# The last 64 of 256 columns of du x B on GpSimd, B and C rows spread by broadcasting transfers, mask through TensorE

**Profile.** One profiled execution on the slowest core, in us unless ns is written; L12 is line 12 of the kernel. 1 busy time (PEld: TensorE's weight loads), 2 busy tenths in 40 slices (PEclk: granted clock), 3 DMA queues, 4 the chain that ended last, 5 costly groups with the idle time before them and its releaser, 6 DMA issues.

```text
span 195.6 us, 2792 instructions; the slowest of 8 cores (191.3 to 195.6 us)
## 1 busy us (share of the span) xinstructions
PE 164.2 (84%) x905; PEld 97.2 (50%) x905; DVE 138.9 (71%) x290; ACT 108.3 (55%) x282; POOL 78.7 (40%) x77
## 2 busy tenths in 40 slices
PE   7689475799798659999785988789989999789992
PEld 2268351235454425554442944256456796345940
DVE  4757999999999999976797249766972006346445
ACT  3149996955976448897658077104826440139200
POOL 1117236749977665673532019702342000018010
PEclk9979889699999996999999699789999999999999
DMA  5899950000000000021003000000000000000000
GB/s 79 224 325 336 313 205 3 2 0 8 16 16 15 12 0 3 0 65 44 0 2 96 15 0 0 3 0 0 2 0 3 0 0 3 0 0 3 0 0 15
DMA packets 6894, 8.85 MB, mean 45 GB/s; under 512 B 2912, under 2 KB 5728, under 8 KB 6624
## 3 DMA queue, kind: packets, MB, share of 16 engines
q1 hardware_dynamic: 6880, 8.68, 15.2%
HBM read 7.24 MB, written 0.07 MB: 37 GB/s over the span
## 4 chain that ended last, share of the span: by engine, by line
PE 36%; DVE 21%; issue 18%; ACT 13%; POOL 8%; DMA 2%; POOLq 0%; DVEq 0%; SPq 0%; ACTq 0%
PE ps L1417 34%; DVE hst L746 6%; POOL hc L504 3%; ACT ps L1174 3%; DMA x_res<-x 2%; ACT att L1316 2%; DVE xn L610 1%; PE ps L1425 1%; ACT hst L1304 1%; DVE relu_u L880 1%; DVE att L372 1%; POOL rstd L417 1%; POOL att L355 1%; DVE dbu L756 1%; DVE hc L975 1%
## 5 line engine op out<-in xcount | busy, mean ns | idle before, releaser
L504 POOL TENSOR_TENSOR hc<-hst,cbc 128x1024 f32<-128x1024 f32 x14 | 33.0, 2360 | 18.4 <-DVE hst L746 18.4
L1417 PE MATMUL ps<-hc,w_first 128*128 128x512 f32 x64 | 33.5, 652 | 2.6 <-POOL hc L504 2.6
L1174 ACT ACTIVATE ps<-delta,acol 128x256 f32<-128x256 f32 x64 | 27.2, 472 | 7.0 <-DVE hst L746 6.9
L417 POOL TENSOR_TENSOR rstd<-veps,mhalf 128x2 f32<-128x2 f32 x10 | 7.1, 713 | 56.8 <-DVE veps L605 56.8
L746 DVE TENSOR_TENSOR_SCAN hst<-ps,hst,dbu 128x512 f32<-128x512 f32 x16 | 20.2, 1275 | 1.1 <-ACT ps L1174 1.1
L731 DVE TENSOR_TENSOR dbu<-du,ps 128x1024 f32<-128x1024 f32 x16 | 19.4, 1218 | 1.4
L746 DVE TENSOR_TENSOR_SCAN hst<-ps,dbu 128x512 f32<-128x512 f32 x16 | 19.1, 1212 | 0.0
L1417 PE MATMUL ps<-parts 128*128 128x512 bf16 x63 | 17.7, 419 | 1.2 <-DVE parts L618 1.2
L1417 PEld LDWEIGHTS ps<-hc,w_first 128*128 128x128 f32 x64 | 11.7, 200 | 13.9 <-issue 9.3
L1417 PE MATMUL ps<-parts,pickb 128*128 128x256 bf16 x64 | 11.0, 281 | 7.6 <-ACT cbc L1187 7.5
L1417 PEld LDWEIGHTS ps<-parts,pickb 128*128 128x128 bf16 x64 | 5.8, 102 | 14.1 <-ACT cbc L1187 9.5
(11 more groups left out here) (229 smaller groups left out, 350.7 us busy)
## 6 DMA issues: line engine op xcount, KB each, us to landing
w_soft<-pack_soft SPq DMA_DIRECT2D x1, 2060.0 KB, 16.7
w_xatt<-pack_xatt SPq DMA_DIRECT2D x1, 1041.0 KB, 11.9
q_slots<-qparts SPq DMA_DIRECT2D x16, 64.0 KB, 2.6
w_linatt<-pack_linatt SPq DMA_DIRECT2D x1, 897.0 KB, 19.5
w_moe<-pack_moe SPq DMA_DIRECT2D x1, 588.0 KB, 18.0
w_moe<-pack_moe SPq DMA_DIRECT2D x1, 580.0 KB, 19.7
w_mixer<-pack_mixer SPq DMA_DIRECT2D x1, 552.0 KB, 7.8
w_inner<-pack_inner SPq DMA_DIRECT2D x1, 512.0 KB, 6.0
```

The costliest lines, as they stand in the source:

```text
L417: nc.gpsimd.tensor_tensor(rstd[:, b, :], veps[:, b, :], mhalf[:, :], ALU.pow).then_inc(s["rstd_ready"], 1)
L504: nc.gpsimd.tensor_tensor(hc[:, p % 2], hst[:, 2 * i:2 * i + 2], cbc[:, p % 2].rearrange("p k (o t) -> p k o t", o=1) .to_broadcast([P, 2, ...
L1174: ins = a.activation(ps[:, DA_BANK[k], dh * S + dh:(dh + 1) * S], delta[:, b, dh, dh:S], ACT.Exp, scale=acol[:, dh, n:n + 1])
L1417: return nc.tensor.matmul(out, lhsT, rhs, start=start, stop=stop, **kw)
```

**Starting point.**

| | before |
|---|---|
| time, median of 3 runs | 198.52 us (198.01 to 198.94) |
| the profiled execution's own time | 197.34 us |
| its span (slowest core) | 195.6 us |
| busy share: PE, DVE, ACT, POOL | 84%, 71%, 55%, 40% |

**Reference program.**

```python
# layer 0: scan over 256 steps, 256 inner channels, 16 states
delta = jax.nn.softplus(dt_raw @ W_dt.T + b_dt)
deltaA = jnp.exp(delta[..., None] * A)
deltaB_u = delta[..., None] * B_ssm[:, :, None, :] * x_conv[..., None]

def step(h, inp):
    dA, dBu, c = inp
    h = dA * h + dBu
    y = jnp.einsum('bds,bs->bd', h, c)
    return (h, y)
y = ys.transpose(1, 0, 2) + x_conv * D
y = y * jax.nn.silu(z)
return y @ W_out.T

# layer 1: attention with SiLU
scores = jnp.einsum('bhqd,bhkd->bhqk', q, k) * SCALE
scores = jnp.where(mask == 0, NEG_INF, scores)
attn = jax.nn.silu(scores)
out = jnp.einsum('bhqk,bhkd->bhqd', attn, v)
```

**Modification.**

- GpSimd multiplies the last 64 of each 256 columns of du x B for pairs 2 to 15 (`share`); VectorE's `enter` does the first 192 of these pairs, all 256 of pairs 0 and 1.
- ScalarE copies the 32 B and C rows of a half to SBUF, a transfer stores them to DRAM, and transfers read them back spread over 128 partitions: two full C rows a pair, and the last 64 columns of two B rows. TensorE's spreading of C and ScalarE's copies of it go; those of B stay.
- The mask is a term of 0 or -1e9 that TensorE adds to the scores through an identity matmul in bf16. The multiplications of the weights by the mask go. GpSimd makes the terms in the loop (pairs 9 and 11) instead of the whole mask in the prologue.
- The last 32 keys lie in the same buffer as the others, and their scores take 4 matmuls of 32 rows a group instead of 2 of 64.
- The gate of z of the second half moves from the prologue to pair 9 (matmul, copy) and behind the loop (SiLU); the edge addition moves behind the pair's second scan; five of the nine pairs that hold a unit of layer 4's preparation move by one (11 to 15 become 10 to 14); weight loads are issued between the row transfers.

```diff
+POOL_SHARES = tuple(range(2, 16))
+SHARE = 64
+WHOLE = S - SHARE
-SOFT_AT = (5, 6, 7, 8, 11, 12, 13, 14, 15)
+SOFT_AT = (5, 6, 7, 8, 10, 11, 12, 13, 14)
...
-        def mask_unit(n, i, eng, ops):
-            part = weights[n % 3][:, 2 * i:2 * i + heads, :]
-            ops.tensor_tensor(part, part, keep[:, i // 2, b:b + 1, :].to_broadcast([P, heads, S]),
-                              ALU.mult).then_inc(s["xm_ready%d" % (i == 1)], 1)
...
+            def spread_b(p):
+                if n >= C_BUFS:
+                    sp.wait_ge(s["share_ready"], n - C_BUFS + 1)
+                sp.dma_start(bbc[:, n % C_BUFS], c_dram[b, 2 * i:2 * i + 2, WHOLE:S].rearrange("(o k) t -> o k t", o=1)
+                             .to_broadcast([P, 2, SHARE])).then_inc(s["b_ready%d" % (n % C_BUFS)], 16)
+            def spread_c(p):
+                if p >= C_BUFS:
+                    sp.wait_ge(s["hc_ready"], p - C_BUFS + 1)
+                sp.dma_start(cbc[:, p % C_BUFS].rearrange("p k t -> p (k t)"),
+                             c_dram[b, NS + 2 * i:NS + 2 * i + 2].rearrange("(o k) t -> o (k t)", o=1)
+                             .to_broadcast([P, 2 * S])).then_inc(s["c_ready%d" % (p % C_BUFS)], 16)
+                if p + 1 in POOL_SHARES and p + 1 != PAIRS:
+                    spread_b(p + 1)
...
-            nc.gpsimd.tensor_scalar(keep[:, :, :, :], mask_i[:, :, :, :], 0.0, 0.0, ALU.is_equal,
-                                    ALU.is_equal).then_inc(s["keep_ready"], 1)
+            def mask_terms(b):
+                nc.gpsimd.tensor_scalar(masked[:, :, b, :], mask_i[:, :, b, :], 0.0, MASKED_SCORE, ALU.is_equal,
+                                        ALU.mult).then_inc(s["masked_ready"], 1)
...
+            def share(p):
+                pool.wait_ge(s["du_ready"], b + 1)
+                pool.wait_ge(s["h_ready"], 2 * (p - 1))
+                pool.wait_ge(s["b_ready%d" % (n % C_BUFS)], 16 * (n // C_BUFS + 1))
+                nc.gpsimd.tensor_tensor(dbu[:, p % 2, :, :, WHOLE:S], du[:, b, :, WHOLE:S]
+                                        .rearrange("p (o a) t -> p o a t", o=1).to_broadcast([P, 2, DH, SHARE]),
+                                        bbc[:, n % C_BUFS].rearrange("p k (o t) -> p k o t", o=1)
+                                        .to_broadcast([P, 2, DH, SHARE]), ALU.mult).then_inc(s["share_ready"], 1)
...
             for p in range(NB * PAIRS - 1):
+                if p + 2 in POOL_SHARES:
+                    share(p + 2)
                 weigh(p)
+                if p == PAIRS + 1:
+                    mask_terms(0)
+                if p == PAIRS + 3:
+                    mask_terms(1)
...
-            mask_unit(0, 1, pool, nc.gpsimd)
             norm(1, 1)
-            for g in range(1, G):
-                mask_unit(g, 1, pool, nc.gpsimd)
...
+                n = WHOLE if p in POOL_SHARES else S
+                v.tensor_tensor(dbu[:, p % 2, :, :, 0:n], du[:, b, :, 0:n].rearrange("p (o a) t -> p o a t", o=1)
...
+                if p in POOL_SHARES:
+                    dve.wait_ge(s["share_ready"], POOL_SHARES.index(p) + 1)
                 dve.wait_ge(s["da_ready"], 2 * p + k + 1)
...
                 scan(p, 0)
-                if PAIRS <= p + 1 < NB * PAIRS:
-                    add_edges(p + 1)
...
                 scan(p, 1)
+                if PAIRS <= p + 1 < NB * PAIRS:
+                    add_edges(p + 1)
...
+            def rows_copied(b):
+                a.copy(c_rows[:, :], ps[0:32, BC_BANK[b], 0:S]).then_inc(s["rows_copied"], 1)
...
-            def rows_c(p):
-                a.copy(cbc[:, p % 2].rearrange("p k t -> p (k t)"), ps[:, C_BANK, :]).then_inc(s["c_ready"], 1)
...
+                    mm(ps[:, bank, 0:n * S].rearrange("p (j t) -> p j t", j=n), identb[:, :],
+                       masked[:, i // 2, b:b + 1, :].to_broadcast([P, n, S]), stop=False, skip_group_check=True)
...
-                            ins = mm(ps[64 * k:64 * k + 64, bank, 0:S], kz_last[:, hp].rearrange("p j k -> p (j k)"),
-                                     q_slots[:, b, hp, :], skip_group_check=True)
+                            for j in range(2):
+                                at = 64 * k + 32 * j
+                                ins = mm(ps[at:at + 32, bank, 0:S], kz[:, j, hp, P:KPAD], q_slots[:, b, hp, :],
+                                         start=False, skip_group_check=True)
```

More of the change, by code:

```diff
@@ L54 @@
 LARGEST_LOG = 81.8
+MASKED_SCORE = -1e9
 WARM_START, WARM_ROWS, WARM_COPY, WARM_NORM, WARM_GATHER = 10, 1, 2, 9, 4
@@ L85 @@
 B_BANK = (0, 6)
-C_BANK = 1
+C_BUFS = 3
+POOL_SHARES = tuple(range(2, 16))
+SHARE = 64
+WHOLE = S - SHARE
 DA_BANK = (2, 3)
@@ L182, in build @@
         valid = sb("valid_tile", [P, TILES])
-        keep = sb("keep", [P, 2, NB, S], BF16)
+        masked = sb("masked", [P, 2, NB, S], BF16)
+        identb = sb("identb", [P, P], BF16)
         pickb = sb("pickb", [P, 32], BF16)
@@ L211, in build @@
         hst = sb("hst", [P, NS, DH, S])
-        cbc = sb("cbc", [P, 2, 2, S])
+        cbc = sb("cbc", [P, C_BUFS, 2, S])
+        bbc = sb("bbc", [P, C_BUFS, 2, SHARE])
+        c_rows = sb("c_rows", [32, S])
+        c_dram = nc.dram_tensor("c_dram", (NB, 32, S), F32).ap()
         hc = sb("hc", [P, 2, 2, DH, S])
@@ L356, in normalise, with c_landed @@
                               ALU.mult).then_inc(s["weights_ready%d" % (n >= POOL_WEIGHTS)], 1)
+        def c_landed(eng, p):
+            eng.wait_ge(s["c_ready%d" % (p % C_BUFS)], 16 * (p // C_BUFS + 1))
         def weighed(eng, n):
@@ L380, in _, with load @@
                 sp.dma_start(x_res[:, b * TT:(b + 1) * TT, :], xv[:, b * TT:(b + 1) * TT, :]).then_inc(s["ld_x%d" % b], 16)
-            for pk in ("first", "inner", "mixer", "xatt", "soft", "moe0", "linatt", "moe1"):
+            def load(pk):
                 sp.dma_start(w[pk]["all"][:, :], pack_d[pk]).then_inc(s["ld_" + pk], 16)
+            for pk in ("first", "inner", "mixer", "xatt"):
+                load(pk)
+                if pk == "inner":
+                    sp.dma_start(valid[:, :], valid_d).then_inc(s["ld_valid"], 16)
@@ L383, in _, with store_rows @@
                 if pk == "mixer":
-                    sp.dma_start(valid[:, :], valid_d).then_inc(s["ld_valid"], 16)
                     sp.dma_start(mask_i[:, 0, :, :], mask_d).then_inc(s["ld_mask"], 16)
                     sp.dma_start(mask_i[:, 1, :, :], maskr_d).then_inc(s["ld_mask"], 16)
+            def store_rows(b):
+                sp.wait_ge(s["rows_copied"], b + 1)
+                sp.dma_start(c_dram[b], c_rows[:, :]).then_inc(s["rows_stored"], 16)
+            def spread_b(p):
+                b, i = divmod(p, PAIRS)
+                n = POOL_SHARES.index(p)
+                if n >= C_BUFS:
+                    sp.wait_ge(s["share_ready"], n - C_BUFS + 1)
+                sp.dma_start(bbc[:, n % C_BUFS], c_dram[b, 2 * i:2 * i + 2, WHOLE:S].rearrange("(o k) t -> o k t", o=1)
+                             .to_broadcast([P, 2, SHARE])).then_inc(s["b_ready%d" % (n % C_BUFS)], 16)
@@ new lines, in spread_c @@
+            def spread_c(p):
+                b, i = divmod(p, PAIRS)
+                if i == 0:
+                    sp.wait_ge(s["rows_stored"], 16 * (b + 1))
+                if p >= C_BUFS:
[5 more added lines that the diff above has]
+                    spread_b(p + 1)
@@ L389, in _ @@
+            store_rows(0)
+            for p in range(C_BUFS):
+                spread_c(p)
+            for n, pk in enumerate(("soft", "moe0", "linatt", "moe1")):
+                load(pk)
+                spread_c(C_BUFS + n)
+            store_rows(1)
+            sp.wait_ge(s["rows_stored"], 16 * NB)
+            spread_b(PAIRS)
+            spread_c(C_BUFS + 4)
             sp.wait_ge(s["xk_low"], 1)
-            sp.wait_ge(s["kz_zeroed"], 2)
+            sp.wait_ge(s["kz_zeroed"], 1)
             for slot, (_, k) in enumerate(SLOTS):
+                spread_c(C_BUFS + 5 + slot)
@@ L392, in _ @@
                 for j in range(2):
                     at = SLOT * slot + HD * j
-                    rows = slice(DK * j, DK * (j + 1))
-                    sp.dma_start(kz[at:at + HD, j], kparts[rows, k, 0:P]).then_inc(s["xk_slots"], 16)
-                    sp.dma_start(kz_last[at:at + HD, :, j, :], kparts[rows, k, P:KPAD]).then_inc(s["xk_slots"], 16)
+                    sp.dma_start(kz[at:at + HD, j], kparts[DK * j:DK * (j + 1), k, :]).then_inc(s["xk_slots"], 16)
             for b in range(NB):
@@ L424, in masked_rows @@
             def masked_rows(b):
-                pool.wait_ge(s["xc_ready"], DH * (b + 1))
                 pool.wait_ge(s["ld_valid"], 16)
[L428 to L431, removed]
+                for dh in range(DH):
+                    pool.wait_ge(s["xc_ready"], DH * b + dh + 1)
+                    ins = nc.gpsimd.tensor_tensor(
+                        xcm[:, b, dh].rearrange("p (t c) -> p t c", c=P), xc[:, b, dh].rearrange("p (t c) -> p t c", c=P),
```

(38 more changed lines are left out.)

70 lines of the change are left out of this document (20 added, 50 removed).

**Predicted.** VectorE was taken as the scan loop's bound, busy 64.2 of 68 us. Gains of 1.5 (scan loop), 1.8 and 0.3 us (attention) made 3.6, less 0.8 for transfer waits: 2.8 us, so 195.7 us, range 192.3 to 200.0.

**Outcome.**

| | before | after |
|---|---|---|
| time, median | 198.73 us (198.01 to 199.31, 4 runs) | 204.18 us (201.36 to 204.42, 4 runs) |
| the profiled execution's own time | 197.34 us | 204.18 us |
| its span (slowest core) | 195.6 us | 202.4 us |
| busy share: PE, DVE, ACT, POOL | 84%, 71%, 55%, 40% | 82%, 62%, 50%, 38% |

What follows compares the result with a forecast made beforehand.

Steps and rivals of the forecast that it cites:

- VectorE's saving: Scan loop: a quarter less of VectorE's 1.22 us product saves about 0.28 us a pair, 3.9 us over 14 pairs.
- Of 3.9 us I count about 1.5 as kept: Scan loop: VectorE waits for GpSimd's shares around pairs 5 and 11 to 14, leaving about 1.5 us of gain.
- GpSimd's 58.9 us: Scan loop, 24 to 92 us: GpSimd's busy sum, 45.8 us plus 9.4 for shares and 3.7 for mask terms.
- The places named: Scan loop: VectorE waits for shares around pair 5 (step sizes) and pairs 11 to 14 (mask terms).
- Less about 0.8 us for waits on the transfers: Row transfers standing behind GpSimd's products: waits on them take about 0.8 us off the 3.6 us gain.
- TensorE's and ScalarE's relief from the C rows: Scan loop: TensorE's C rows and ScalarE's copies had room, so removing them brings little.
- The attention was forecast to gain 2.1 us: Attention: masking of VectorE and GpSimd goes, gaining 1.8 us in the first half and 0.3 us in the second.
- The mask matmuls: Attention: 0.26 us for 512 columns, about 0.65 us for each of 8 groups, 5.2 us of TensorE filling its gaps.
- The 1.8 us forecast for the first half: Attention, first half: normalisation rows come sooner; TensorE waited 1.86 us for them, GpSimd's 1.18 us mask product nearby; 1.8 us gained.
- 0.3 forecast: Attention, second half: masks chained VectorE, but TensorE has about 13 us to do in 13.4 us; 0.3 us gained.
- The prologue: Before the loop: 0 us gained, since the gate that leaves ScalarE is replaced by a row copy.
- The way to end slower that I named: Scan loop: late shares and row round trips cost 0.4 us for 14 pairs, 5.6 us, giving 202.0 us; slower 0.21.

Runs made afterwards that it cites:

- old B rows: The change with transfers of B rows left out after the first two, all shares computed from rows of pairs 2 and 3: 198.25 us, 1.0018 of before.

**Why the prediction was wrong.**

The prediction was 195.7 us, between 192.3 and 200.0 us, with 68% on faster. Measured were 204.18 us against 198.73 us, a ratio of 1.0229 (1.0118 to 1.0339).

The main cause: the 64 columns that GpSimd takes over put a row transfer and GpSimd's whole queue ahead of VectorE's scans and TensorE's sums. With the rest of the change kept and only these shares taken out, the kernel takes 193.39 us, 0.9807 of the kernel before. So the shares cost 4.2%, about 8.4 us, known to some 2.7 us, and the rest gains 3.8 us. With the shares computed from rows already in place, and only the later transfers left out, the kernel takes 1.0018 of before: half the cost goes with the transfers of the B rows, half stays with GpSimd's products, each half known to about 2 us.

- VectorE's saving was forecast as 0.28 us a pair, 3.9 us in all. Right in size: a product went from 1.22 to 0.95 us, and the sum from 19.4 to 15.7 us. None of it reached the end.
- "Of 3.9 us I count about 1.5 as kept" is the step that failed. I compared sums: GpSimd's 58.9 us against VectorE's 60.3 us in 68, and expected VectorE to wait for late shares. The price was not far off (a share cost 0.73 us, not 0.67), but a sum says nothing of order, and VectorE did not wait for shares: 0.4 us in all on the slowest core. In the program a share waits for the same two scans as the product that follows it, since it writes into the buffer that those scans read. So it cannot use the time in which GpSimd waits for VectorE; it stands between the scans and the product. TensorE's sum waits for that product, and TensorE has the next B rows and the gate of z behind the sum. TensorE's waits for GpSimd's products were 2.6 us before (and 7.5 us for ScalarE's copies of C rows, now gone), 9.7 us with the rest of the change but no shares, and 18.4 us in the change, each on the slowest core; the scan stage took 69.7, 68.9 and 77.7 us. Even without a single wait for B rows it took 72.0 us. That the place of the share ahead of the product does it is read from the program and the chain of waits; no run moved it.
- The delay is in part paid again in TensorE's clock, which the prediction left out. Behind the wait for the late product of pair 7 four matmuls of the sums took 3.78 us, where others take 1.98 us; over the 64 of them the busy time was 36.8 us on the slowest core, 33.5 us before.
- The places named were right in part. GpSimd's step sizes for the second half, near pair 5, stand right before the product of pair 5, and that product is on the chain of waits of the kernel with the B rows in place. The mask terms at pairs 9 and 11 are not what costs: made before the loop, with old B rows in both kernels, they changed the ratio from 1.0018 to 0.9973, with intervals that overlap, and the scan stage not at all.
- "Less about 0.8 us for waits on the transfers" was mis-sized most: 8.6 us of such waits in the median core (5.4 to 13.3 us), and about 4.2 us of time. The two differ in part because GpSimd would often have waited for VectorE's scans at that place anyway: it sat idle before its shares for 16.0 us on the slowest core of the change, and for 8.9 us with the B rows in place. Two things make the rows late. The B rows of a pair are asked for only when GpSimd has ended the product of four pairs earlier, a share and a product (3.1 us) and small jobs before they are wanted, and take 4.4 us (median) to land, at pair 9 6.7 us. And in the first half weight loads of 4.1 MB stand between them in the same queue: rows issued at 29.57 us landed at 38.9 us. With the loads moved away, one of them ahead of the first rows, the kernel was still 1.5 to 2.7% above before, as the first rows then stood behind that load; the scan stage was 2.6 us shorter.
- TensorE's and ScalarE's relief from the C rows was counted as little. Without shares the scan stage took 68.9 us, 0.8 us less than before, with C rows by transfer and the gate moved; so this held, and C rows by transfer did not hold up a product there.
- The attention was forecast to gain 2.1 us. It gained 1.0 us in the change (37.1 to 36.1 us in the median core; on the slowest cores, where TensorE's clock differed too, 38.5 to 36.1 us). In the kernel without shares it gained 2.6 us (34.5 us). The mask matmuls cost about what was said (0.22 us from start to start for 512 columns, 0.26 forecast). The 1.8 us forecast for the first half did not come: TensorE's wait for VectorE's normalised rows stayed, 1.79 us against 1.86 us. VectorE's normalisation, 1.43 us beside a mask product of GpSimd before, now runs beside GpSimd's clearing of a buffer and takes 1.98 us, 0.60 us with GpSimd at rest. That GpSimd's neighbour is the cause is inferred from this; no run moved the clearing. In the median core it took 22.6 us before and 22.1 us after from the first half's first score to the second half's, 0.5 us for 1.8 forecast, and from there to the last output matmul 14.5 us before and 13.95 us after, 0.5 us for 0.3 forecast. The difference of 1.6 us between 36.1 and 34.5 us, in equal programs, goes with TensorE's clock and is no gain of the change.
- The prologue was left at 0; the first product of du x B came 1.2 us earlier in the change and 0.4 us earlier without shares, in medians of cores that lie up to 2.7 us apart. No run took it apart.
- The way to end slower that I named, shares late in most pairs and the round trip of the row transfers, 202.0 us, is near to what happened, though shares waited for rows at four pairs of 14 on the slowest core, for 3.3 us each in the mean, and not at most of them. I gave it too little weight, since I took GpSimd's free 22 us of 68 as a reserve. Most of it, 18.4 us, was waits for VectorE's scans right before its products, and no share could be done in them.

What stays open: how much of the transfers' half is late asking, how much the weight loads ahead, and how much the traffic of 256-byte pieces. A kernel that asked for all B rows of a half in one transfer of 512 KB took 1.0461 of before, since that transfer itself took 11.1 us to land, and C rows behind it came late too. And the half that stays with GpSimd's products was followed on the chain of waits, around pairs 5 to 9, but no run put share and product in the other order.

**What to carry to other kernels.**

When work moves to an engine with idle time, do not compare sums of busy time. Ask for each piece who waits for it and what stands behind it in the order of both engines; here a 0.73 us share stood ahead of the product on which TensorE's whole queue hung. A row that must come by transfer needs its request earlier than the work by the landing time under load, 4.4 us in the median and up to 9.5 us here, and not behind weight loads; if its buffer is freed by the very engine that waits for it, the landing time becomes part of the loop. Take a mixed change apart: here 3.8 us of gain were hidden under 8.4 us of loss.

**What the runs showed of the hardware that was not expected.**

Two instructions of VectorE on SBUF (128x128, f32) took 1.98 us beside a GpSimd memset of 1.80 us, 1.43 us beside a GpSimd product of 1.15 us, and 0.60 us with GpSimd at rest. The scans and products of the loop, which read PSUM, kept their durations with the shares in (1.21 us and 1.22 us for the full forms, as before).

A transfer that spreads 16 rows of 256 bytes over 128 partitions (512 KB) landed after a median of 11.1 us, while one of rows of 2 KB (256 KB) took 3.2 to 5.4 us in the same loop (medians of a core, over all kernels), a weight load of the same 512 KB 5.0 to 7.0 us, and weight loads together moved over 300 GB/s in parts of the prologue.

TensorE's granted clock fell behind some of its waits, and that shows in stages without any other difference; a mean between 0.5 and 1 is a mix of its two levels, 1.2 and 2.4 GHz. The attention takes 34.5 us on six cores without shares and 36.1 us on six cores of the change. On the slowest core of the change (windows: us, busy us and counts of PE, PEld, DVE, ACT, POOL, then the granted clock, DMA share, GB/s) the clock was 0.86 in the second stretch, and the matmuls of the values took 0.61 us at 109.7 us and 0.35 us at 113.9 us:

```profile
64.00:78.00 14.00, 11.22 (x38) 6.84 (x39) 7.89 (x12) 4.06 (x11) 12.44 (x10) 0.76 0.38 93
...
110.00:120.00 10.00, 9.48 (x67) 5.61 (x69) 3.17 (x8) 6.20 (x23) 0.00 (x0) 0.86 0.17 43
```

```profile
109.74 1.22 PE L1477 MATMUL ps<-att,vrd 128*128 128x256 f32 x2
...
113.94 0.70 PE L1477 MATMUL ps<-att,vrd 128*128 128x256 f32 x2
```

The slow ones follow a gap of 1.79 us in which TensorE waited for VectorE's normalised rows. The wait alone does not decide it: two cores of the change had the same 1.79 us, kept a clock of 1.00 through the attention and took 34.5 us. The same fall is in the scan stage: from 64 to 78 us, behind the late B rows of pair 9, the clock was 0.76, so a late transfer is paid for a second time in slower matmuls (700 ns against 652 ns in the mean for the sums over states).
